# One transfer of 2.75 MB for the load of a unit, issued between the unit's two stores, in place of two half loads

## The chip, the cores and the metric

The kernel runs on one core of a Trainium2 chip. The metric is the device time of one execution in microseconds (us). Five engines take part, each with its own instruction queue: TensorE (PE in the rows, with PEld for its weight loads), VectorE (DVE), ScalarE (ACT), GpSimd (POOL) and SyncE (SP), which here only issues DMA transfers. The transfers run on the core's 16 DMA engines.

## The reference

What is computed is a group normalization, a depthwise 5 x 5 convolution on its result, a gate, and a residual sum, for 32 images of 112 x 112 pixels and 96 channels in float32:

```
B, H, W, CH, N = (32, 112, 112, 96, 5)
g = x.reshape(B, H, W, 32, 3)                 # 32 groups of 3 channels
n = (g - mean) / sqrt(var + 1e-5)             # per image and group
conv = depthwise_conv(n, kernel, 'SAME')      # 5 x 5, one filter per channel
out = x + (conv * alpha + bias) * n + n
```

## The kernel before

The work is cut into 64 units: 32 channel groups, each in two sets of 16 images. A unit's slice of x is 2.75 MB. On the chip it lies on 128 partitions with 21504 bytes each, in one of X_SLOTS = 6 slots of the tile x. A unit has 12 jobs (strips of the image times channels), handled as 6 pairs; three pairs are a half unit, called c = 0 or 1 (CHUNKS = 2).

A unit goes through these stages. SP loads x. VectorE takes statistics of it (`bn_stats`, L230, 16 instructions, one per image). TensorE averages them over partitions (L329), VectorE, ScalarE and GpSimd turn them into a scale and a shift. ScalarE writes the normalized g (L201). TensorE convolves g with weights that ScalarE has scaled (L362, the bulk of its work). VectorE multiplies the convolution's result by g in the gate (L268, one per pair). GpSimd adds this to x in place (L473, one per pair, `pair_added`). SP stores x.

The stages overlap across units. While TensorE convolves unit u, VectorE gates u and takes the statistics of unit u + 3: the first three of their 16 instructions come directly after the gate of pair 0. They wait for both halves of the load. VectorE's program order is fixed by hand, so whatever stands behind these instructions, the next gate among it, waits with them.

SP's program is the part that the change touches. Ahead of the loop it issues the loads of units 0 to 5 and the constants, which are small. Then, for each unit u, it does this for c = 0 and c = 1 in turn: it waits until three more pairs of unit u are added, issues the store of that half (L138), then waits until the same half of unit u - 1 has been stored, and issues the load of that half of unit u + 5 into the slot that has come free (L131). Behind every second unit stands a load of filter taps (L145, 252 KB). All go through one queue, so the DMA engines take them in this order. There are 58 units (6 to 63) whose load is issued in the loop; a load issued in unit u is needed in unit u + 2.

Below, s0(u) and s1(u) are the two stores of unit u, l0(u) and l1(u) the two half loads, and L(u) is the single load of the changed kernel.

Of the kernel before, what the change touches and what calls it, by code (L numbers as in the profile page):

```python
# [27 lines left out]
UNITS = GROUPS * UNITS_PER_GROUP  # L28
# [3 lines left out]
CHUNKS = 2  # L32
CHUNK_JOBS = JOBS // CHUNKS
# [3 lines left out]
X_SLOTS = 6  # L37
# [14 lines left out]
def build(nc, x_in, taps_in, masks_in, alpha_in, bias_in, matrices_in, out):  # L52
# [5 lines left out]
    with ExitStack() as ctx:  # L58
        def sb(name, shape):
            return ctx.enter_context(nc.sbuf_tensor(name, shape, fp32))  # L60

        def sem(name):
            return ctx.enter_context(nc.semaphore(name))

        x = sb("x", [P, X_SLOTS, JOBS, UNIT_IMAGES, PATCHES])
# [29 lines left out]
        scratch = ctx.enter_context(nc.psum_tensor("scratch", [P, 4, 128], fp32))  # L95
        offset_ps = scratch[:, 0, 0:2 * UNIT_IMAGES].rearrange("p (b e) -> p b e", e=2)

        x_loaded = [[sem(f"x_loaded{s}_{c}") for c in range(CHUNKS)] for s in range(X_SLOTS)]
        x_stored = [[sem(f"x_stored{s}_{c}") for c in range(CHUNKS)] for s in range(X_SLOTS)]
        taps_loaded = [sem(f"taps_loaded{s}") for s in range(W_SLOTS)]  # L100
        constants_loaded = sem("constants_loaded")
# [21 lines left out]

        @block.sync
        def _(sp):
            def load(u, c):
                slot, visit = u % X_SLOTS, u // X_SLOTS
                if visit:
                    sp.wait_ge(x_stored[slot][c], visit * 16)
                jobs = slice(c * CHUNK_JOBS, (c + 1) * CHUNK_JOBS)  # L130
                sp.dma_start(x[:, slot, jobs].rearrange("p n b j -> p (n b j)"),  # L131
                             x_in[u, :, c, :]).then_inc(x_loaded[slot][c], 16)

            def store(u, c):
                slot = u % X_SLOTS
                sp.wait_ge(pair_added, u * PAIRS + (c + 1) * CHUNK_PAIRS)
                jobs = slice(c * CHUNK_JOBS, (c + 1) * CHUNK_JOBS)
                sp.dma_start(out[u, :, c, :],  # L138
                             x[:, slot, jobs].rearrange("p n b j -> p (n b j)")
                             ).then_inc(x_stored[slot][c], 16)  # L140

            def load_taps(group):
                if group >= W_SLOTS:
                    sp.wait_ge(weights_ready, group - W_SLOTS + 1)
                sp.dma_start(taps[:, group % W_SLOTS].rearrange("p c e m -> p (c e m)"),  # L145
                             taps_in[group]).then_inc(taps_loaded[group % W_SLOTS], 16)

            for c in range(CHUNKS):
                load(0, c)
            sp.dma_start(matrices[:], matrices_in).then_inc(constants_loaded, 16)  # L150
            sp.dma_start(masks[:], masks_in).then_inc(constants_loaded, 16)  # L151
            sp.dma_start(alpha[:], alpha_in.to_broadcast([P, 1])).then_inc(constants_loaded, 16)
            sp.dma_start(bias[:], bias_in.to_broadcast([P, 1])).then_inc(constants_loaded, 16)
            load_taps(0)
            for u in range(1, X_SLOTS):
                for c in range(CHUNKS):
                    load(u, c)
                if u == 1:
                    load_taps(1)
            for u in range(UNITS):  # L160
                ahead = u + X_SLOTS - 1
                for c in range(CHUNKS):
                    store(u, c)
                    if u >= 1 and ahead < UNITS:
                        load(ahead, c)
                if u % 2 == 0 and u // 2 + 2 < GROUPS:
                    load_taps(u // 2 + 2)
            for slot in range(X_SLOTS):
                visits = (UNITS - slot + X_SLOTS - 1) // X_SLOTS
                for c in range(CHUNKS):  # L170
                    sp.wait_ge(x_stored[slot][c], visits * 16)
# [49 lines left out]
        def _(dve):  # L221
            STEPS = 2

            def statistics(u, images):
                slot = u % X_SLOTS
                for b in images:
                    if b == 0:
                        for c in range(CHUNKS):
                            dve.wait_ge(x_loaded[slot][c], (u // X_SLOTS + 1) * 16)
                    last = nc.vector.bn_stats(moments[:, u % 2, b].rearrange("p e n -> p (e n)"),  # L230
                                              x[:, slot, :, b, :])
                    if b == UNIT_IMAGES - 1:
                        last.then_inc(moments_ready, 1)
# [51 lines left out]
            def first_chain(u):  # L285
                subtract_mean(u)
                square_offsets(u)
                sum_squares(u)

            statistics(0, range(UNIT_IMAGES))  # L290
            statistics(1, range(0, 3))
            first_chain(0)
            statistics(1, range(3, 7))
            invert_root(0)
            statistics(1, range(7, UNIT_IMAGES))
# [300 lines left out]
```

## Time and profile before

| | us |
|---|---|
| median of 3 runs | 955.96 |
| lowest and highest run | 955.76, 956.75 |
| the profiled execution's own time | 958.07 |
| its span | 956.2 |
| TensorE busy | 919.5 (96%) |
| VectorE busy | 889.2 (93%) |
| GpSimd busy | 869.6 (91%) |
| ScalarE busy | 662.5 (69%) |
| granted TensorE clock, mean share | 0.996 |

The profiled execution lies 2.1 us above the median. An engine that is nearly always busy bounds the time only if something else is not pacing it, so the waits and the chain of work that ended last are read beside the table.

### The profile page before, as it was taken

What the parts mean: (1) busy time and instruction counts of PE and PEld (TensorE: products, weight loads), DVE (VectorE), ACT (ScalarE), POOL (GpSimd) and SP (SyncE); (2) the same over time, 40 slices, a digit from 0 to 9 for tenths busy, and PEclk for the clock granted to TensorE, in tenths of its full rate; (3) what the DMA queues carried; (4) which work ended last, traced back from release to release, by engine and by line L of the source; (5) the groups of instructions that cost most, each with busy time, mean ns of one, the idle gap of its engine ahead of it and who ended that gap; (6) DMA issues with size and microseconds to landing.
All of it is one profiled execution on the core that took longest, in us unless ns stands there. A gap on an engine that the chain in (4) does not pass through costs nothing.

```text
span 956.2 us, 32520 instructions
## 1 busy us (share of the span) xinstructions
PE 919.5 (96%) x13824; PEld 738.9 (77%) x13824; DVE 889.2 (93%) x1734; ACT 662.5 (69%) x1306; POOL 869.6 (91%) x716
## 2 busy tenths in 40 slices
PE   0799999999999999999999999999999999999996
PEld 0487788788888788778878888888888868878885
DVE  5799999999999999999999999999999999999953
ACT  1667767766866866876766776776786676686670
POOL 0599999999999999999999999999999999999997
PEclk9999999999999999999999999999999999999998
DMA  8869999999999999999999999999999999999745
GB/s 351 366 241 369 399 402 398 397 399 391 405 406 395 398 399 391 407 403 399 398 394 391 403 399 403 401 395 401 392 403 405 395 390 397 392 401 405 290 196 210
DMA packets 42193, 362.74 MB, mean 379 GB/s; under 512 B 5056, under 2 KB 9280, under 8 KB 9280
## 3 DMA queue, kind: packets, MB, share of 16 engines
q1 hardware_dynamic: 42048, 360.67, 94.7%
q8 instruction: 108, 1.77, 0.7%
q14 instruction: 37, 0.30, 0.1%
HBM read 184.49 MB, written 176.16 MB: 377 GB/s over the span
## 4 chain that ended last, share of the span: by engine, by line
PE 89%; DVE 3%; DMA 3%; POOL 2%; issue 1%; SPq 0%; POOLq 0%; ACT 0%; DVEq 0%
PE conv L362 87%; DMA x<-x_in 3%; PE averages L329 3%; DVE moments L230 2%; POOL x L473 2%; DVE t L268 1%; POOLq L58 0%; ACT L194 0%; DVE moments L249 0%; SPq L131 0%; DVE square_sum L254 0%; POOL newton_a L453 0%; DVE scratch L241 0%; SPq L151 0%; POOL rstd L455 0%
## 5 line engine op out<-in xcount | busy, mean ns | idle before, releaser
L362 PE MATMUL conv<-g,weights 64*64 64x448 f32 (+1 forms) x12288 | 915.3, 449 | 0.0
L362 PEld LDWEIGHTS conv<-g,weights 64*64 64x64 f32 x12288 | 701.6, 133 | 173.8 <-issue 82.5
L473 POOL TENSOR_TENSOR x<-x,t 128x896 f32<-128x896 f32 x384 | 796.7, 2106 | 34.3 <-DVE t L268 34.2
L201 ACT ACTIVATE g<-x,shift,rstd 128x336 f32<-128x336 f32 x1016 | 577.0, 662 | 242.9 <-DVE t L268 239.1
L268 DVE SCALAR_TENSOR_TENSOR t<-conv,bias_plus_one,g 128x896 f32<-128x896 f32 x384 | 433.0, 1128 | 42.5 <-PE conv L362 41.7
L230 DVE BATCH_NORM_STATS2 moments<-x 128x6 f32<-128x336 f32 x1024 | 447.5, 495 | 1.3 <-DMA x<-x_in 1.3
L329 PEld LDWEIGHTS averages<-moments,matrices 64*64 64x64 f32 x1024 | 57.8, 136 | 31.0 <-issue 19.6
L329 PE MATMUL averages<-moments,matrices 64*64 64x16 f32 x1024 | 50.1, 204 | 25.7 <-DVE moments L230 25.6
L183 ACT ACTIVATE weights<-taps,tap_scale 128x504 f32<-128x504 f32 x96 | 61.6, 712 | 0.0
L329 PEld LDWEIGHTS averages<-square_sum,matrices 64*64 64x64 f32 x512 | 42.3, 134 | 3.4 <-DVE square_sum L254 3.0
L329 PE MATMUL averages<-square_sum,matrices 64*64 64x16 f32 x512 | 35.8, 193 | 2.3 <-DVE square_sum L254 2.2
L449 POOL TENSOR_TENSOR newton_a<-minus_half_var,rstd_raw 128x16 f32<-128x16 f32 x64 | 14.2, 222 | 25.7 <-DVE rstd_raw L261 25.7
L453 POOL TENSOR_SCALAR newton_a<-newton_b 128x16 f32<-128x16 f32 x64 | 16.2, 253 | 5.6
L455 POOL TENSOR_TENSOR rstd<-newton_a,rstd_raw 128x16 f32<-128x16 f32 x64 | 14.2, 222 | 5.3
L451 POOL TENSOR_TENSOR newton_b<-newton_a,rstd_raw 128x16 f32<-128x16 f32 x64 | 14.2, 222 | 5.0
L457 POOL TENSOR_TENSOR shift<-neg_mean,rstd 128x16 f32<-128x16 f32 x64 | 14.2, 222 | 5.0
L191 ACT ACTIVATE neg_mean<-averages 128x16 f32<-128x16 f32 x64 | 10.1, 158 | 11.8 <-PE averages L329 11.8
L261 DVE RECIPROCAL rstd_raw<-std 128x16 f32<-128x16 f32 x64 | 15.1, 235 | 2.2 <-ACT std L194 2.2
L194 ACT ACTIVATE std<-averages,eps 128x16 f32<-128x16 f32 x64 | 16.8, 262 | 0.0
L192 ACT ACTIVATE minus_half_var<-averages,minus_half_eps 128x16 f32<-128x16 f32 x64 | 16.6, 259 | 0.0
L254 DVE TENSOR_REDUCE square_sum<-moments 128x16 f32<-128x64 f32 x64 | 14.1, 220 | 2.2
L249 DVE SCALAR_TENSOR_TENSOR moments<-scratch,offset 128x32 f32<-128x32 f32 x64 | 13.0, 204 | 2.2
(15 smaller groups left out, 36.9 us busy)
## 6 DMA issues: line engine op xcount, KB each, us to landing
x<-x_in SPq DMA_DIRECT2D x128, 1344.0 KB, 12.1
out<-x SPq DMA_DIRECT2D x128, 1344.0 KB, 8.9
taps<-taps_in SPq DMA_DIRECT2D x32, 252.0 KB, 11.9
matrices<-matrices_in SPq DMA_DIRECT2D x1, 64.0 KB, 8.1
masks<-masks_in SPq DMA_DIRECT2D x1, 1.5 KB, 8.2
alpha<-alpha_in SPq DMA_DIRECT2D x1, 0.5 KB, 8.4
bias<-bias_in SPq DMA_DIRECT2D x1, 0.5 KB, 9.2
```

The lines of the kernel that those rows point to most:

```text
L183: last = nc.scalar.activation(blocks[:, :, :, 0:MAIN], taps[:, slot], ACT.Copy, scale=tap_scale[:, variant:variant + 1])
L192: nc.scalar.activation(minus_half_var[:], var_ps, ACT.Identity, scale=-0.5, bias=minus_half_eps[:, 0:1])
L194: nc.scalar.activation(std[:], var_ps, ACT.Sqrt, bias=eps[:, 0:1]).then_inc(std_ready, 1)
L201: last = nc.scalar.activation(g[:, u % G_SLOTS, :, b, 1:1 + PATCHES], x[:, u % X_SLOTS, :, b, :], ACT.Identity, scale=rstd[:, u % 2, b:b + ...
L230: last = nc.vector.bn_stats(moments[:, u % 2, b].rearrange("p e n -> p (e n)"), x[:, slot, :, b, :])
L261: nc.vector.reciprocal(rstd_raw[:], std[:]).then_inc(rstd_raw_ready, 1)
L268: nc.vector.scalar_tensor_tensor(t[:, pair % T_SLOTS], conv[pair % PSUM_PAIRS][:, :, :, 0:PATCHES].rearrange("p n b j -> p (n b) j"), bias ...
L329: return nc.tensor.matmul(columns[into * HALF:(into + 1) * HALF], matrices[inputs, matrix, :], values[inputs], start=start, stop=stop)
L362: return nc.tensor.matmul(conv[pair % PSUM_PAIRS][into * HALF:(into + 1) * HALF, j, :, first:last], weights[inputs, u // UNITS_PER_GROUP % ...
L449: nc.gpsimd.tensor_tensor(newton_a[:], minus_half_var[:], rstd_raw[:], ALU.mult).then_inc(pool_step, 1)
L453: nc.gpsimd.tensor_scalar(newton_a[:], newton_b[:], 1.5, None, ALU.add).then_inc(pool_step, 1)
L473: nc.gpsimd.tensor_tensor(xp, xp, tp, ALU.add).then_inc(pair_added, 1)
```

## The change

The two half loads of a unit become one transfer of all 12 jobs, 21504 bytes in a row per partition where there were twice 10752. It stands between the store of the first half and the store of the second half of unit u. Since it fills the whole slot, it waits for both stores of unit u - 1. VectorE waits for one semaphore instead of two. Ahead of the loop the loads of units 0 to 5 are single transfers too.

```diff
             for u in range(UNITS):
                 ahead = u + X_SLOTS - 1
-                for c in range(CHUNKS):
-                    store(u, c)
-                    if u >= 1 and ahead < UNITS:
-                        load(ahead, c)
+                store(u, 0)
+                if u >= 1 and ahead < UNITS:
+                    load(ahead)
+                store(u, 1)
...
-            def load(u, c):
+            def load(u):
                 slot, visit = u % X_SLOTS, u // X_SLOTS
                 if visit:
-                    sp.wait_ge(x_stored[slot][c], visit * 16)
-                jobs = slice(c * CHUNK_JOBS, (c + 1) * CHUNK_JOBS)
-                sp.dma_start(x[:, slot, jobs].rearrange("p n b j -> p (n b j)"),
-                             x_in[u, :, c, :]).then_inc(x_loaded[slot][c], 16)
+                    for c in range(CHUNKS):
+                        sp.wait_ge(x_stored[slot][c], visit * 16)
+                sp.dma_start(x[:, slot].rearrange("p n b j -> p (n b j)"),
+                             x_in[u].rearrange("p c m -> p (c m)")).then_inc(x_loaded[slot], 16)
...
-                        for c in range(CHUNKS):
-                            dve.wait_ge(x_loaded[slot][c], (u // X_SLOTS + 1) * 16)
+                        dve.wait_ge(x_loaded[slot], (u // X_SLOTS + 1) * 16)
```

In SP's queue, units 1 and 2 of the loop, before (128x2688 is a half unit in elements, and the names in brackets are the semaphores waited for):

```order
L138 DMA out<-x 128x2688 [waits pair_added]
L131 DMA x<-x_in 128x2688 [waits x_stored0_0]
L138 DMA out<-x 128x2688 [waits pair_added]
L131 DMA x<-x_in 128x2688 [waits x_stored0_1]
L138 DMA out<-x 128x2688 [waits pair_added]
L131 DMA x<-x_in 128x2688 [waits x_stored1_0]
```

and the same place now:

```order
L138 DMA out<-x 128x2688 [waits pair_added]
L131 DMA x<-x_in 128x5376 [waits x_stored0_1,x_stored0_0]
L138 DMA out<-x 128x2688 [waits pair_added] x2
L131 DMA x<-x_in 128x5376 [waits x_stored1_1,x_stored1_0]
L138 DMA out<-x 128x2688 [waits pair_added]
L145 DMA taps<-taps_in 128x504 [waits weights_ready]
```

The second half of the load has moved ahead of the second store, the first half has gained a wait for the previous unit's second store, and two stores now follow each other between one load and the next.

At the start of SP's program, difference of the two kernels:

```order
-L131 DMA x<-x_in 128x2688 x2
-L150 DMA matrices<-matrices_in 128x128
-L151 DMA masks<-masks_in 128x3
-L152 DMA alpha<-alpha_in 128x1
-L153 DMA bias<-bias_in 128x1
+L131 DMA x<-x_in 128x5376
+L149 DMA matrices<-matrices_in 128x128
+L150 DMA masks<-masks_in 128x3
+L151 DMA alpha<-alpha_in 128x1
+L152 DMA bias<-bias_in 128x1
 L145 DMA taps<-taps_in 128x504
-L131 DMA x<-x_in 128x2688 x2
+L131 DMA x<-x_in 128x5376
```

One issue stands where two stood, ahead of the same constants; the order of the bytes is the same.

## Rows read from the trace of the kernel before

**Rows 1.** The page: engines' busy us with share and instructions; the chain by engine.
```profile
PE 919.5 (96%) x13824; PEld 738.9 (77%) x13824; DVE 889.2 (93%) x1734; ACT 662.5 (69%) x1306; POOL 869.6 (91%) x716
...
PE 89%; DVE 3%; DMA 3%; POOL 2%; issue 1%; SPq 0%; POOLq 0%; ACT 0%; DVEq 0%
```

**Rows 2.** Stretches of the loop: us, five engines' busy us, clock, DMA share, GB/s.
```profile
300.00:450.00 150.00, 150.00 (x2287) 120.77 (x2283) 145.96 (x289) 111.28 (x221) 142.53 (x116) 1.00 1.00 399
750.00:895.00 145.00, 144.62 (x2204) 114.75 (x2200) 139.94 (x273) 104.95 (x208) 137.22 (x112) 1.00 1.00 395
```

**Rows 3.** Waits from 64 to 895 us: total us, times, longest; then SP's, whole span.
```profile
DVE moments L230 <- DMA x<-x_in: 1.1, 2, 0.9
...
SPq L138 <- POOL x L473: 784.9, 128, 32.2
```

**Rows 4.** VectorE in order of time: statistics of units 53, 54, 55 begin (start, us, idle).
```profile
752.18 1.32 DVE L230 BATCH_NORM_STATS2 moments<-x 128x6 f32<-128x336 f32 x3
...
767.37 1.33 DVE L230 BATCH_NORM_STATS2 moments<-x 128x6 f32<-128x336 f32 x3 [0.85 <-DMA x<-x_in]
...
781.20 1.32 DVE L230 BATCH_NORM_STATS2 moments<-x 128x6 f32<-128x336 f32 x3
```

**Rows 5.** The chain that ended last, there: start, us, what.
```profile
753.90 13.02 DMA x<-x_in
```

**Rows 6.** SP's issues in order of time: s0(49), then s1(49) to s1(51).
```profile
745.48 0.34 SPq L138 DMA_DIRECT2D out<-x  x1
...
753.51 0.34 SPq L138 DMA_DIRECT2D out<-x  x1
753.90 0.43 SPq L131 DMA_DIRECT2D x<-x_in  x1
759.69 0.34 SPq L138 DMA_DIRECT2D out<-x  x1
760.08 0.43 SPq L131 DMA_DIRECT2D x<-x_in  x1
767.69 0.34 SPq L138 DMA_DIRECT2D out<-x  x1
768.08 0.44 SPq L131 DMA_DIRECT2D x<-x_in  x1
...
782.75 0.34 SPq L138 DMA_DIRECT2D out<-x  x1
```

**Rows 7.** Issue to landing in us: s1(49), s0(50), l0(55), s1(50), l1(55).
```profile
out<-x SPq DMA_DIRECT2D x1, 1344.0 KB, 8.7
...
out<-x SPq DMA_DIRECT2D x1, 1344.0 KB, 10.2
...
x<-x_in SPq DMA_DIRECT2D x1, 1344.0 KB, 13.0
...
out<-x SPq DMA_DIRECT2D x1, 1344.0 KB, 8.6
...
x<-x_in SPq DMA_DIRECT2D x1, 1344.0 KB, 12.3
```

**Rows 8.** Median landing of loads, 100 to 880 us; nine stores behind the last load.
```profile
x<-x_in SPq DMA_DIRECT2D x110, 1344.0 KB, 12.1
...
DMA to landing us min/median/max: 4.6/4.7/6.8
```

**Rows 9.** The start in order of time: SP's first loads, VectorE's first statistics.
```profile
0.72 0.86 SPq L131 DMA_DIRECT2D x<-x_in  x2
...
12.82 6.64 DVE L230 BATCH_NORM_STATS2 moments<-x 128x6 f32<-128x336 f32 x16
...
19.73 1.33 DVE L230 BATCH_NORM_STATS2 moments<-x 128x6 f32<-128x336 f32 x3 [0.26 <-DMA x<-x_in]
```

**Rows 10.** SP's issues behind the last load: the first stores of units 60 and 61.
```profile
902.51 0.33 SPq L138 DMA_DIRECT2D out<-x  x1
...
916.68 0.33 SPq L138 DMA_DIRECT2D out<-x  x1
```

More of the change, by code:

```diff
@@ L96, in build @@
         offset_ps = scratch[:, 0, 0:2 * UNIT_IMAGES].rearrange("p (b e) -> p b e", e=2)
-        x_loaded = [[sem(f"x_loaded{s}_{c}") for c in range(CHUNKS)] for s in range(X_SLOTS)]
+        x_loaded = [sem(f"x_loaded{s}") for s in range(X_SLOTS)]
         x_stored = [[sem(f"x_stored{s}_{c}") for c in range(CHUNKS)] for s in range(X_SLOTS)]
@@ L146, in load_taps @@
                              taps_in[group]).then_inc(taps_loaded[group % W_SLOTS], 16)
-            for c in range(CHUNKS):
-                load(0, c)
+            load(0)
             sp.dma_start(matrices[:], matrices_in).then_inc(constants_loaded, 16)
@@ L155, in _ @@
             for u in range(1, X_SLOTS):
-                for c in range(CHUNKS):
-                    load(u, c)
+                load(u)
                 if u == 1:
@@ L161, in _ @@
                 ahead = u + X_SLOTS - 1
-                for c in range(CHUNKS):
-                    store(u, c)
-                    if u >= 1 and ahead < UNITS:
-                        load(ahead, c)
+                store(u, 0)
+                if u >= 1 and ahead < UNITS:
+                    load(ahead)
+                store(u, 1)
                 if u % 2 == 0 and u // 2 + 2 < GROUPS:
@@ L227, in statistics @@
                     if b == 0:
-                        for c in range(CHUNKS):
-                            dve.wait_ge(x_loaded[slot][c], (u // X_SLOTS + 1) * 16)
+                        dve.wait_ge(x_loaded[slot], (u // X_SLOTS + 1) * 16)
                     last = nc.vector.bn_stats(moments[:, u % 2, b].rearrange("p e n -> p (e n)"),
```

## The prediction, made before the changed kernel ran

> **What bounds the kernel now.** I read the page first, then the stretches of the loop, then the waits, and last one place in order of time. The page says that the chain of work that ended last is 89% TensorE, and that TensorE is busy for 919.5 us of the span [rows 1]. The stretches say that it never idles in an ordinary part of the loop, 150.00 of 150.00 us, at a full granted clock, with VectorE at 145.96 and GpSimd at 142.53 [rows 2]. The DMA engines are full too: share 1.00 at 399 GB/s [rows 2]. So two things run at their limit side by side, and the question is which one gives the pace. The regular distance between the same store of two neighbouring units is 759.69 - 745.48 = 14.21 us [rows 6]. Behind the last load, where only stores are left and the DMA engines have room, it is 916.68 - 902.51 = 14.17 us [rows 10]. It hardly changes when half of the traffic is gone, so TensorE sets the pace and the transfers keep up with it.
>
> They keep up narrowly. The half load l1(55) is issued at 768.08 and lands 12.3 us later, at 780.4; the statistics that need it start at 781.20 [rows 4, 6, 7]. That is a slack of 0.8 us. The one before, l1(54), was issued at 753.90 and took 13.02 us, to 766.92 [rows 5]; there VectorE stood idle for 0.85 us until it came [rows 4]. Waits of this sort add up to 1.1 us in the whole loop, in two places, and 0.9 of it is this one [rows 3].
>
> Did this wait reach the end? The second stores around it are issued at 753.51, 767.69 and 782.75 [rows 6], so the distances are 14.18 and 15.06. The second is 0.85 us above the regular 14.21, as much as VectorE waited, and TensorE lost 0.38 us as plain idle time in that stretch (144.62 of 145.00), the rest is not visible as idle time, since the ends of matmuls are modelled [rows 2]. I count 0.85 us of this execution as paid for late loads.
>
> **The change part by part.** I follow the queue at unit 50. The single load L(55) may go when both stores of unit 49 have landed: s1(49) was issued at 753.51 and took 8.7 us, so at 762.2 [rows 6, 7]. The first half load was issued at 760.08 before [rows 6]. The first half thus leaves 2.1 us later, and the second half, which left at 768.08, leaves 5.9 us earlier. Since VectorE waits for both halves, only the later one counts, and it gains.
>
> When does L(55) land? Take the queue's backlog as it was. Before, the queue held s0(50), l0(55), s1(50), l1(55) in this order, and s1(50) landed at 767.69 + 8.6 = 776.3 [rows 6, 7]. Now it holds s0(50), L(55), s1(50). Ahead of the end of L(55) stand as many bytes as stood ahead of the end of s1(50), so it lands at about 776.3. It is needed at 781.20 [rows 4], and the slack rises from 0.8 to about 4.9 us. The median half load takes 12.1 us and the late one 13.02 [rows 5, 8]: a lateness of 0.9 us no longer reaches VectorE. **The loop's gain is the 0.85 us, and no more**, because behind the late load stands TensorE's own pace. What is late next is the gate waiting for TensorE.
>
> The added wait sits on SP. Queued behind it is s1(u). L(55) leaves at 762.2, s1(50) is not ready before 767.69 [rows 6], so SP stands free 5.5 us ahead of it, and nobody waits for SP: its 784.9 us of waiting are waits for GpSimd's sums [rows 3]. The taps load behind s1(u) moves forward by the 0.43 us of one issue [rows 6]; by the program these taps are scaled two units later, so nobody is near to waiting for them. What the issue of one transfer with rows of 21504 bytes costs, the trace does not show. A half load costs 0.43 [rows 6]; between 0.43 and twice that, it is hidden by the same 5.5 us. I take 0. If the cover were gone it would be at most 0.43 us later for one store, which only a later load waits for. One semaphore wait fewer on VectorE is worth nothing visible.
>
> Does the added wait let the DMA engines run dry? That is the unknown cost. Between the landing of s1(u-1) and the first bytes of L, the engines have s0(u) to work on. How long is that? l0(55) landed at 760.08 + 13.0 = 773.1 and s0(50), the transfer ahead of it, at 759.69 + 10.2 = 769.9 [rows 6, 7], so a half unit occupies the queue for 3.2 us. The other side is the fixed part of a transfer, from issue to first byte and from last byte to semaphore. A store on an idle queue lands in 4.6 to 4.7 us, and in 6.8 at worst [rows 8]. Less 3.2 of data this leaves 1.4 to 3.6 us. I take 1.5, by the median 4.7, because at this moment the queue holds stores only, as it does in those rows. Then 3.2 - 1.5 = 1.7 us of cover are left, and the DMA engines don't run dry. With the worst value the gap would be 3.6 - 3.2 = 0.4 us per unit.
>
> The Trainium skill speaks against the change here. Its page "DMA: Bandwidth & Descriptors", section "Latency and other measured facts", gives the access latency of HBM as 0.2 us on average and 2 us at high load, and calls it the main part of a transfer's fixed cost of about 2 us. By that, a fixed part measured on an idle queue is too small for a full one: an estimate from the page is 2.0 + 1.8 = 3.8 us, a gap of 0.6 us per unit, and some 30 us in the sum. No row of before separates the fixed part from the backlog on a full queue, so the rule stands as a rival, below.
>
> The start. SP issues two half loads in 0.86 us [rows 9] and now one transfer, so the constants are issued up to 0.43 us earlier, behind the same bytes in the same queue. VectorE's first statistics begin at 12.82 and it later waits 0.26 us for the load of unit 1 [rows 9]. At best this wait goes, -0.26 us; at worst the load of unit 1 comes later by the 0.9 us that one load was seen to be late, +0.9. I take 0, as bytes and order are unchanged. The end is unchanged: the last two stores stand where they stood.
>
> Sum, against the profiled execution's own 958.07 us: -0.85 in the loop, 0 at the start, 0 for SP, so 957.2. The median run is 955.96, 2.1 us shorter, and the three runs spread over 1.0 us, about as much as one late load. How much of the 0.85 us an unprofiled run pays lies between 0 and 0.85. I take two thirds, 0.55: **955.4 us**.
>
> **The rivals.**
>
> *The DMA engines run dry (slower).* If s0(u) is done before the first bytes of L arrive, each unit leaves the queue empty for the difference. For it: the share of 1.00 [rows 2] leaves no room to make this up. Against it: the cover of 1.7 us, and a queue that carries a backlog at this point. It decides from the point where the fixed part exceeds 3.2 us. At the worst row, 0.4 us per unit over 58 units is 23 us, of which the slack of 4.9 us swallows the first part: +18 us, **974 us**.
>
> *The full queue slows more than the loads (faster).* If transfers that alternate less leave the engines a bit faster in every unit, the pace could fall from 14.21 to the 14.17 us seen where no loads run [rows 6, 10]: 0.04 x 58 = 2.3 us and the 0.85 us, so **952.8 us**. Against it: TensorE has no idle time in the loop that the DMA share could explain [rows 2], and a difference of 0.04 us between two units is as large as the scatter of such distances (14.18 and 14.21).
>
> *The change does nothing.* The hardware may take a row of 21504 bytes in pieces and the late loads of the profiled execution may not occur in the others. Then the time stays at **956.0 us**. For it: the runs are 2.1 us shorter than the profiled execution. It differs from my forecast by less than can be measured.
>
> **How the numbers follow.** About 0.2%, 1.9 us, is what a measurement of this kernel can tell from no change. Chances: my forecast 0.66, nothing 0.16, faster rival 0.11, engines dry 0.07. The forecast's own bounds are -0.85 in the loop and -0.26 at the start on one side, 954.8, and +0.9 at the start on the other, 956.9. With the first two cases the range holds 0.82; I let it reach somewhat towards the faster rival, as the pace is read from few distances, and by the scatter of the runs upward: 953.9 to 957.2. Faster by over 0.2% (below 954.05) is the faster rival and a little of the forecast, 0.13. Slower (above 957.87) is the dry queue and 0.02 of surprises at the start, 0.09. Within 0.2%: 0.78.
>
> **What would show it.** In the profile after, loads of 2688 KB, 58 of them in the loop, each issued about 2 us behind the first store of its unit and landing 10 to 15 us later. No wait of VectorE for x in the loop. Statistics every 14.2 us, with no distance of 15. If I am wrong on the queue, the DMA share falls well below 1.00 while VectorE waits for x in unit after unit; if the faster rival holds, the distances are 14.17 throughout. A later first matmul would be the start's term.

## The result, and the profile after

The changed kernel takes **1016.9 us** (median of 4 runs, 1008.5 to 1026.4) where the kernel before takes 956.4 (4 runs, 955.8 to 958.3). The ratio is 1.060, 95% interval 1.057 to 1.063. The run of 1026.4 us counts as a slow execution and is not in the ratio. The prediction was 955.4 us with a range up to 957.2. Some 60 us are lost, about 1.04 us in each of the 58 units that have a load in the loop.

The page of the changed kernel (engines' busy us with share and instructions; the chain by engine) answers to [rows 1].

```profile
PE 942.1 (92%) x13824; PEld 654.2 (64%) x13824; DVE 889.2 (87%) x1734; ACT 663.7 (65%) x1306; POOL 873.1 (86%) x716
...
DMA 74%; PE 16%; DVE 4%; POOL 3%; SPq 2%; issue 1%; POOLq 0%; ACT 0%
```

The chain has changed hands: 74% transfers instead of 89% TensorE. The stretches of the loop (columns as in [rows 2]) say the same.

```profile
300.00:450.00 150.00, 143.56 (x2136) 98.03 (x2129) 133.44 (x259) 99.81 (x198) 131.97 (x109) 1.00 0.97 367
750.00:895.00 145.00, 138.16 (x2043) 89.94 (x2039) 130.38 (x257) 95.94 (x191) 127.22 (x105) 1.00 0.97 367
```

TensorE idles 6.4 of 150 us where it idled none, at the full granted clock. The DMA engines move 367 GB/s instead of 399 and yet show a share of 0.97. The waits (total us, times, longest), from 64 to 895 us, stand against [rows 3]: first VectorE, then SP.

```profile
DVE moments L227 <- DMA x<-x_in: 69.5, 42, 3.3
...
SPq L130 <- DMA out<-x: 563.5, 53, 12.9
```

VectorE waits for x 42 times instead of twice, 69.5 us instead of 1.1. The wait that the change adds is paid 53 times at some 10.6 us each. I had forecast 2. Why, the chain that ended last shows in order of time (start, us, what; L131 issues the load), in a stretch that repeats:

```profile
297.06 13.83 DMA out<-x
...
310.95 0.34 SPq L131
...
311.34 14.89 DMA out<-x
...
326.30 0.34 SPq L131
...
326.69 15.13 DMA out<-x
...
341.88 0.34 SPq L131
```

This is a closed circle, and no computing engine is in it. s1 is issued at 311.34 and lands 14.89 us later, at 326.23. Until then SP holds the next single load back. It goes at 326.30, the next s1 directly behind it at 326.69, and that one needs 15.13 us again. From one s1 to the next it takes 14.28, 15.35 and 15.58 us (issues at 297.06, 311.34, 326.69 and 342.27). The landings (issue to landing, us) of three transfers that follow each other in the queue, s0 issued at 300.51, L at 310.95 and s1 at 311.34, say what the 15 us are:

```profile
out<-x SPq DMA_DIRECT2D x1, 1344.0 KB, 15.2
...
x<-x_in SPq DMA_DIRECT2D x1, 2688.0 KB, 12.0
...
out<-x SPq DMA_DIRECT2D x1, 1344.0 KB, 14.9
```

s0 lands at 315.74, L at 322.98, s1 at 326.23; the s1 before landed at 310.89. So between two landings of s1 the queue moves a load of filter taps (issued at 297.53, landed at 311.54) and s0 in 4.85 us, L in 7.24 and s1 in 3.25: a whole unit of traffic, one piece behind the other, 15.3 us. Before, s1(49) landed 8.7 us after its issue [rows 7], with only the half load l0 between s0 and it.

### The profile page after: what moved, and what is told of

Same layout as the page of the kernel before. It is cut to its first block, busy times and chain, and to the rows that moved or that the text cites. A ratio compares the mean times of both kernels' runs of the same rounds, so it can differ in the third digit from the quotient of the medians.

```text
span 1020.0 us, 32450 instructions
## 1 busy us (share of the span) xinstructions
PE 942.1 (92%) x13824; PEld 654.2 (64%) x13824; DVE 889.2 (87%) x1734; ACT 663.7 (65%) x1306; POOL 873.1 (86%) x716
## 3 DMA queue, kind: packets, MB, share of 16 engines
q1 hardware_dynamic: 32832, 360.66, 92.9%
## 4 chain that ended last, share of the span: by engine, by line
DMA 74%; PE 16%; DVE 4%; POOL 3%; SPq 2%; issue 1%; POOLq 0%; ACT 0%
DMA out<-x 66%; PE conv L359 15%; DMA x<-x_in 7%; POOL x L470 2%; DVE moments L227 2%; SPq L131 1%; DVE t L265 1%; DMA bias<-bias_in 1%; PE averages L326 1%; POOLq L58 0%; ACT L192 0%; DVE moments L246 0%; SPq L151 0%; DVE square_sum L251 0%; SPq L130 0%
## 5 line engine op out<-in xcount | busy, mean ns | idle before, releaser
L359 PE MATMUL conv<-g,weights 64*64 64x448 f32 (+1 forms) x12288 | 933.5, 450 | 0.0
L359 PEld LDWEIGHTS conv<-g,weights 64*64 64x64 f32 x12288 | 610.3, 133 | 259.9 <-issue 171.8
L326 PEld LDWEIGHTS averages<-square_sum,matrices 64*64 64x64 f32 x512 | 33.8, 134 | 62.4 <-DVE square_sum L251 61.7
L189 ACT ACTIVATE neg_mean<-averages 128x16 f32<-128x16 f32 x64 | 10.4, 163 | 17.5 <-PE averages L326 17.2
L450 POOL TENSOR_SCALAR newton_a<-newton_b 128x16 f32<-128x16 f32 x64 | 16.2, 254 | 5.6
L452 POOL TENSOR_TENSOR rstd<-newton_a,rstd_raw 128x16 f32<-128x16 f32 x64 | 14.3, 223 | 5.4
L448 POOL TENSOR_TENSOR newton_b<-newton_a,rstd_raw 128x16 f32<-128x16 f32 x64 | 14.3, 223 | 5.0
L454 POOL TENSOR_TENSOR shift<-neg_mean,rstd 128x16 f32<-128x16 f32 x64 | 14.3, 223 | 5.0
L258 DVE RECIPROCAL rstd_raw<-std 128x16 f32<-128x16 f32 x64 | 15.1, 236 | 2.2 <-ACT std L192 2.2
L251 DVE TENSOR_REDUCE square_sum<-moments 128x16 f32<-128x64 f32 x64 | 14.1, 220 | 2.2
## 6 DMA issues: line engine op xcount, KB each, us to landing
out<-x SPq DMA_DIRECT2D x128, 1344.0 KB, 14.9
```

The costliest lines, as they stand in the source:

```text
L258: nc.vector.reciprocal(rstd_raw[:], std[:]).then_inc(rstd_raw_ready, 1)
L326: return nc.tensor.matmul(columns[into * HALF:(into + 1) * HALF], matrices[inputs, matrix, :], values[inputs], start=start, stop=stop)
L359: return nc.tensor.matmul(conv[pair % PSUM_PAIRS][into * HALF:(into + 1) * HALF, j, :, first:last], weights[inputs, u // UNITS_PER_GROUP % ...
L450: nc.gpsimd.tensor_scalar(newton_a[:], newton_b[:], 1.5, None, ALU.add).then_inc(pool_step, 1)
```

## The experiments

Theory A: the long rows of the single load are slow. Theory B: the added wait lets the DMA engines run dry. The first four kernels take the change apart.

**Halves in the changed place.** From the changed kernel, two half loads in place of the single one, at the same place behind the same waits.

```diff
-                sp.dma_start(x[:, slot].rearrange("p n b j -> p (n b j)"),
-                             x_in[u].rearrange("p c m -> p (c m)")).then_inc(x_loaded[slot], 16)
+                for c in range(CHUNKS):
+                    jobs = slice(c * CHUNK_JOBS, (c + 1) * CHUNK_JOBS)
+                    sp.dma_start(x[:, slot, jobs].rearrange("p n b j -> p (n b j)"),
+                                 x_in[u, :, c, :]).then_inc(x_loaded[slot], 16)
```

> Two half loads (10752 bytes per partition each) back to back at the changed kernel's place, behind both waits; only the row length and the number of transfers go back. Theory A (long rows: load packets of 21504 bytes took 1007 ns on average beside stores and about 800 alone, so the DMA engines fall behind): the time returns to about 956 us, 960 at most. Theory B (the wait: the load waits for the second store of the unit before, and the next second store stands behind the load, so load and store run in a serial loop): stays at 1010 to 1020 us.

Measured 1019.0 us, ratio 1.066 (1.060 to 1.073). Two transfers lose as much at this place as one, so the size of the transfer does not explain the loss.

**The single load behind both stores.** From the changed kernel; the wait is long satisfied there.

```diff
                 store(u, 0)
+                store(u, 1)
                 if u >= 1 and ahead < UNITS:
                     load(ahead)
-                store(u, 1)
```

> The single transfer of 2.75 MB stands behind both stores of the unit, so that the store that it waits for is a whole unit old and the wait ends at once; the row length stays at 21504 bytes. Theory A (long rows): still slow, 1000 to 1020 us. Theory B (the wait): 956 to 962 us, a little over before at most because the first half leaves 8 us later.

Measured 1003.2 us, ratio 1.0485 (1.047 to 1.050). SP no longer waits for a store, and still 46 us are lost. The stretch of the loop (columns as above):

```profile
300.00:450.00 150.00, 146.06 (x2168) 96.73 (x2163) 138.15 (x272) 103.97 (x207) 135.62 (x111) 1.00 1.00 378
```

A share of 1.00 and only 378 GB/s, or 5.64 MB / 378 GB/s = 14.9 us per unit (360.66 MB go through the queue for 64 units).

**The wait alone.** From the kernel before, where l0 now also waits for the s1 of the unit done, as the single load does.

```diff
                 if visit:
-                    sp.wait_ge(x_stored[slot][c], visit * 16)
+                    for stored in x_stored[slot]:
+                        sp.wait_ge(stored, visit * 16)
```

> The kernel before with one thing added: the first half load waits for both stores of the unit before. Theory A (long rows): 956 us. Theory B (the wait): the first half leaves 2 us later in each unit, the DMA engines lose that time where they have none to spare, 970 us or more.

Measured 956.8 us, ratio 0.9997 (0.9988 to 1.0006): nothing. SP's waits, 64 to 895 us, here and then in the first experiment:

```profile
SPq L130 <- DMA out<-x: 99.9, 55, 3.0
```

```profile
SPq L130 <- DMA out<-x: 568.9, 53, 13.6
```

Here is the wait of 2 us that I had forecast, 99.9 / 55 = 1.8, and it is free, as forecast. The two kernels have the same wait for l0 and the same transfers. They differ in one thing: where l1 stands, behind s1 here, ahead of it there. With the whole load ahead of s1 the wait is 10.7 us, and 62 us are lost.

**Halves behind both stores.** From the kernel before: both stores, then `load(ahead)`, which issues both half loads back to back. Neither long rows nor a wait that holds.

```diff
-                for c in range(CHUNKS):
-                    store(u, c)
-                    if u >= 1 and ahead < UNITS:
-                        load(ahead, c)
+                store(u, 0)
+                store(u, 1)
+                if u >= 1 and ahead < UNITS:
+                    load(ahead)
```

> Two half loads back to back behind both stores of the unit: neither the long rows nor a wait that holds. Both theories: 956 to 962 us. A time near 1000 would say that the place of the load, not its rows nor its wait, is what costs.

Measured 1001.5 us, ratio 1.0465 (1.045 to 1.048). Theory A is gone, and B as I had put it. What costs is the order of the pieces in the queue: s, s, load costs some 45 us, s, load, s some 60.

### Do the computing engines slow the transfers?

In the kernel with the single load behind both stores a part of the DMA packets took up to twice as long as the rest, twice per unit, at about the same places of the computation. So there were two new theories. H1: the order of the kinds costs the DMA engines time by itself. H2: engines at work on SBUF slow them.

**Transfers alone, a full queue.** No computing; each store waits for its unit's load. Once in the order of before, once as s, s, load.

```diff
             def store(u, c):
                 slot = u % X_SLOTS
-                sp.wait_ge(pair_added, u * PAIRS + (c + 1) * CHUNK_PAIRS)
+                for half in x_loaded[slot]:
+                    sp.wait_ge(half, (u // X_SLOTS + 1) * 16)
...
-        @block.scalar
...
```

> All computing is left out: no statistics, convolution, gate or sum, x goes back as it came; only SP's transfers are left, in the order of the kernel before (store, load, store, load of half units), each store waiting for its unit's load alone. It measures what the queue can do in that order. Theory H1 (the order of kinds costs the DMA engines time by itself): 395 to 400 GB/s between the first store and the last load as in the kernel before, some 905 to 920 us in all for the 362 MB. Theory H2 (the transfers are slowed by what the engines do on SBUF at the same time): about 425 GB/s, the rate outside the dips, some 855 to 865 us. Either way this is the base for the next run.

> The same with all computing left out, in the order of the second experiment (both half-unit stores, then the whole load). H1: slower than the alternating order by about 5% (377 GB/s, some 960 us). H2: the same time as the alternating order within 1%, since nothing computes.

Measured 851.5 and 850.5 us. Two stretches of the first and of the second (us, GpSimd busy, clock, DMA share, GB/s):

```profile
300.00:450.00 150.00, 0.00 (x0) 1.00 1.01 429
```

```profile
300.00:450.00 150.00, 0.00 (x0) 1.00 1.01 430
```

With a queue that is always full the order costs nothing: H1 as I had put it falls. A unit's 5.64 MB need 13.1 us at this rate, less than TensorE's 14.2.

**Shorter statistics.** From the single load behind both stores, with the statistics of eight images cut to 2 of 12 jobs.

```diff
                     last = nc.vector.bn_stats(moments[:, u % 2, b].rearrange("p e n -> p (e n)"),
-                                              x[:, slot, :, b, :])
+                                              x[:, slot, 0:2 if b in (5, 6, 7, 8, 12, 13, 14, 15) else JOBS, b, :])
```

> The single load behind both stores (1003 us in its experiment), and of the statistics of images 5 to 8 and 12 to 15 only 2 of 12 jobs are read: that part of the mean and variance is left out. These are the two places with four statistics instructions in a row, at which the rate of the transfers fell in the traces. H1: about 1003 us, VectorE merely waits longer for x. H2: the dips shrink, the rate rises from 378 towards 400 GB/s and the time falls to 950 to 975 us.

> The same with the other eight images' statistics cut short (0 to 4 and 9 to 11), and those at the two places of the dips read in full. H1: about 1003 us as well. H2 with the places as the cause: about 1003 us, the dips stay. If all statistics slow the transfers alike, this falls as far as the run before it.

Measured 995.6 us (ratio 1.041) and 982.8 us (1.028), so the images at the suspected places were worth less than the others. Neither theory had said that. A VectorE with less to do also catches up faster after a late load, so these two runs settle nothing.

**One engine at a time, then two and three.** GpSimd keeps time with its sums of zeros and small additions, and 16 units each run with nothing beside it, ScalarE, VectorE or TensorE (then ScalarE and VectorE, and so on).

```diff
+STAGES = ((), ("ACT",), ("DVE",), ("PE",))
...
+            for u in range(UNITS):
+                if not on("DVE", u):
+                    continue
+                far = u + 3
+                for p, images in enumerate(((0, 3), (3, 5), (5, 9), (9, 12), (12, 16), (16, 16))):
+                    gate(u, p)
+                    if far < UNITS:
+                        statistics(far, range(*images))
```

> What is computed is left out: the transfers of a unit stay in the order of the second experiment (two half-unit stores, then the whole load), GpSimd paces them with its six additions of zeros into x and two additions beside it per unit, about 14.6 us a unit, and beside that there run, for 16 units each: nothing; ScalarE's 16 normalizations; VectorE's 16 statistics and 6 gates; TensorE's matmuls (12 full-width ones per pair, all on zeros). Theory H2 (engines at work on SBUF slow the transfers): the first stage shows packets at 0.40 and 0.80 us throughout, and the stage of the guilty engine shows dips to 250 to 350 GB/s once or twice per unit. Theory H3 (a queue that is paced instead of always full slows by itself): the dips stand in the first stage already. If no single engine is enough, all four stages are free of dips or nearly so.

> The same, with 16 units each of: ScalarE and VectorE; ScalarE and TensorE; VectorE and TensorE; all three. What is computed is left out here too. H2: dips wherever the guilty engine, or the guilty pair, is at work, and in the last stage dips as in the second experiment (some 378 GB/s in the mean if the queue stays behind). H3: dips in every stage alike.

The four stages of the first kernel (us, TensorE, its weight loads, VectorE, ScalarE, GpSimd, clock, DMA share, GB/s):

```profile
60.00:210.00 150.00, 0.00 (x0) 0.00 (x0) 0.00 (x0) 0.00 (x0) 150.00 (x89) 1.00 1.01 417
280.00:430.00 150.00, 0.00 (x0) 0.00 (x0) 0.00 (x0) 99.68 (x176) 150.00 (x89) 1.00 1.01 412
500.00:650.00 150.00, 0.00 (x0) 0.00 (x0) 133.85 (x228) 0.00 (x0) 141.45 (x82) 1.00 1.00 387
720.00:870.00 150.00, 150.00 (x1584) 71.75 (x1580) 0.00 (x0) 0.00 (x0) 150.00 (x89) 1.00 1.00 405
```

That looks like a verdict against VectorE, and it is none. In its stage the clock itself is slower (82 instructions of GpSimd instead of 89), since VectorE waits for loads (10 times, 16.2 us); fewer bytes were asked for. Whether the loads were late because of VectorE, or VectorE's wait delayed the next loads, the stage can't tell. The second kernel has the same fault: with VectorE and TensorE together the units became some 18 us long (310 GB/s), the DMA share 0.81, and nothing can be told from it.

**A clock that touches no SBUF.** VectorE clears PSUM to keep time, nothing else runs. Four stages; the clock by itself came out at 12.6, 14.1, 15.6 and 17.1 us per unit, and the second stage was still working off the backlog of the first. Once as s, s, load, once in the order of before.

```diff
+            for pair in range(UNITS * PAIRS):
...
+                for n in range(PSUM_PAIRS):
...
+                    last = nc.vector.memset(conv[n][:].rearrange("p a b j -> p (a b j)")[:, 0:columns], 0.0)
...
+                nc.vector.memset(scratch[:, 0, 0:1], 0.0).then_inc(pair_added, 1)
```

> Nothing is computed and no engine touches the buffers in SBUF: VectorE only clears PSUM to keep time, and after every sixth of a unit it counts the semaphore on which the stores wait. Order of the second experiment (two half-unit stores, then the whole load); four stages of 16 units, paced at about 12.5, 13.7, 14.9 and 16.1 us per unit (the DMA engines alone need 13.1). Theory H2 (work on SBUF slows the transfers): packets at 0.40 and 0.80 us in every stage, and in the slower stages the DMA engines stand idle, a share of 0.95, 0.88 and 0.81. Theory H3 (the stretched packets are what a queue looks like that is paced by its issues): in the slower stages the same dips at a share near 1.00, with no engine at work on SBUF.

> The same in the order of the kernel before (store, load, store, load of half units). H2: packets at full speed and idle DMA engines here too. H3: dips here too, in the slower stages; if the order matters to the DMA engines by itself, they are shallower here, and the stage of 13.7 us per unit keeps its pace here and not in the grouped order.

Measured 970.5 and 971.7 us, one run each. The first kernel, its second to fourth stage, then two short stretches within the third (us, VectorE, GpSimd, clock, DMA share, GB/s):

```profile
260.00:430.00 170.00, 143.25 (x290) 0.00 (x0) 1.00 1.01 430
500.00:650.00 150.00, 125.71 (x231) 0.00 (x0) 1.00 0.97 363
730.00:900.00 170.00, 141.93 (x239) 0.00 (x0) 1.00 0.86 327
...
573.50:575.50 2.00, 1.59 (x5) 0.00 (x0) 1.00 0.98 258
561.50:564.00 2.50, 2.13 (x4) 0.00 (x0) 1.00 1.01 428
```

No engine is at work on SBUF, and the slow places are there, 258 GB/s with all DMA engines busy. In the third stage the DMA engines are busy for 0.97 x 15.6 = 15.1 us per unit, with bytes that need 13.1 in a full queue; the other order gives 366 GB/s at 0.97, no better. (The 363 GB/s are the clock's pace; what is new is the busy time.) So **H2 falls** as the explanation of the slow places: a queue that is fed by a clock keeps the DMA engines busy longer than a full one, by up to 2 us per unit, with no engine at work on SBUF. That engines at work add nothing is not tested by this. The Trainium skill says in its page "SBUF — State Buffer", section "SBUF: two separate sides", that a transfer is not slowed by a computing engine; this trace fits that, as it has slow places (258 GB/s) without one. What in the queue makes them, no run here shows. That the queue is nearly empty there is not enough: in the changed kernel one of them, 251 GB/s from 319 to 321 us, falls into the move of L, with s1 (issued at 311.34) and the next s0 (316.27) already queued behind.

**The three orders without any computing.** The same clock, and before each unit VectorE waits for the load of the unit three ahead, as the statistics do. The orders: as before, s, s, load, and as changed. The clock was meant to be 14.2 us per unit and came out at 12.6, so these runs show how fast each order can go when the computing is a little faster than in the kernel.

```diff
+                if pair % PAIRS == 0:
+                    for v in range(4) if u == 0 else range(u + 3, min(u + 4, UNITS)):
+                        dve.wait_ge(x_loaded[v % X_SLOTS], (v // X_SLOTS + 1) * 16)
```

> Nothing is computed and no engine touches the buffers in SBUF: VectorE clears PSUM as a clock, 14.2 us for the six steps of a unit (6.2 for the first three, 8.0 for the last three), releases the stores after the third and the sixth step, and before each unit waits for the load of the unit three ahead, as the statistics do. Order of the kernel before. Queue theory (H3): the clock is hardly ever held up, about 14.2 us per unit, as in the kernel before, some 930 to 960 us in all. If computing is needed to slow the queue (H2): also 14.2 us per unit.

> The same in the order of the second experiment (two stores, then the whole load). H3: the clock is held up by loads that land late, 14.6 to 15.0 us per unit, some 25 to 50 us above the alternating order in all (the kernel: 47). H2: 14.2 us per unit, the same time as the alternating order.

> The same in the order of the changed kernel (store, whole load, store, with the load waiting for the unit done two half units before). H3: held up more, 14.8 to 15.4 us per unit, some 40 to 75 us above the alternating order (the kernel: 60). H2: 14.2 us per unit.

Measured 887.0, 943.4 and 1005.2 us, one run each. A stretch of each, in this order (columns as above):

```profile
450.00:600.00 150.00, 121.75 (x272) 0.00 (x0) 1.00 1.01 422
```

```profile
450.00:600.00 150.00, 113.07 (x252) 0.00 (x0) 1.00 1.00 394
```

```profile
300.00:450.00 150.00, 104.59 (x234) 0.00 (x0) 1.00 0.96 362
```

5.64 MB at these rates are 13.4, 14.3 and 15.6 us per unit. This is the answer. The order of before can go faster than TensorE's 14.2 us, so TensorE hides it. The changed order needs 15.6 here and 5.64 MB / 367 GB/s = 15.4 in the whole kernel, so the transfers and the waits that tie them together account for all that it loses, with no engine at work on SBUF.

The order s, s, load needs 14.3 here and 14.9 in the kernel. Why, the chain that ended last shows for the single load behind both stores (start, us, what):

```profile
312.03 14.81 DMA x<-x_in
...
338.11 4.12 POOL x L470 x2
...
342.69 14.08 DMA x<-x_in
```

This order closes a circle too, and half of it is computing. The load goes behind GpSimd's last sum of a unit and lands 14.81 us later; only then the statistics begin, and a unit of computing later GpSimd's last sum, done at 342.23, releases the load after next. That makes 30.66 us for two units. In the run without computing the chain has the same form (its loads land 15.4 to 15.9 us after their issue), with the clock of 12.6 us in place of the unit of computing, 14.2 us at TensorE's pace. So 14.3 is not what the transfers alone need. The 1.6 us that the shorter clock saves in two units are 0.8 per unit, an estimate, where 0.6 are to be explained.

**Loads one store earlier.** What would help a queue like this is the opposite: keep the halves, keep them apart, and issue each one earlier. From the kernel before:

```diff
                 for c in range(CHUNKS):
-                    store(u, c)
                     if u >= 1 and ahead < UNITS:
                         load(ahead, c)
+                    store(u, c)
```

> Everything is computed, from the kernel before: each half-unit load is issued ahead of the store it stood behind, so about 7 us earlier, and stays between two stores. Queue theory: issues stay spread over the unit and the loads land earlier than they are needed, so the 0.85 us of late loads in the kernel before goes: 955 to 956.5 us, no slower. If any load that has to wait for a store just issued (here the store of 8 us before, so some 1 to 2 us) starts the loop of the changed kernel: 965 us or more.

Measured 955.8 us (10 runs, 955.1 to 956.6) against 956.8 (13 runs), ratio 0.9989, interval 0.9979 to 0.9998. Its chain and a stretch of its loop:

```profile
PE 96%; DMA 1%; DVE 1%; SPq 0%; POOLq 0%; POOL 0%; ACT 0%; issue 0%; DVEq 0%
```

```profile
300.00:450.00 150.00, 150.00 (x2282) 122.32 (x2278) 146.10 (x287) 110.38 (x219) 142.44 (x119) 1.00 1.00 400
```

VectorE has no wait for x left in the loop, and the 1.0 us is about what the late loads cost [rows 4, 5]. It beats both kernels, the one before by an amount at the edge of what can be measured. The chain is TensorE's for 96% now, and no load holds it up in the loop.

## Why the prediction was wrong

- **What bounds the kernel before: right.** TensorE paces at 14.2 us. That the transfers keep up "narrowly" was right too: on their own they need 13.4 in this order.
- **The step that failed: "s1(49) was issued at 753.51 and took 8.7 us, so at 762.2".** I took the landing of the store that the load waits for from the trace of before. But the change puts a whole load ahead of every later s1. The s1 of the first six units land 5.2, 10.2, 10.3, 11.4, 13.1 and 14.8 us after their issue, and near 15 it stays (14.89 in the chain above). From the second on each stands behind a load, and that load leaves later and later behind its s0: 0.4 us at 62.84, 4.2 at 95.01, 10.4 at 310.95. Only the first of them, which has no load ahead of it, is within my 8.7. I followed the queue for one unit, where the new order closes a circle over two. I used the right rule one sentence later, for the landing of L (as many bytes ahead of it as ahead of s1 before), and did not ask what then stands ahead of s1.
- **"Only the later half counts, and it gains": wrong with it.** L was to leave 5.9 us ahead of the old l1. In the changed kernel it leaves about 10 us behind s0, not 2, and VectorE waits for it 42 times.
- **SP's wait is free: wrong here, right by itself.** With the wait alone SP waits 1.8 us and nothing is lost. The cover of 5.5 us was counted against a wait of 2; the wait is 10.6, and s1 itself is then held back, since it stands behind the load on SP.
- **"Does the added wait let the DMA engines run dry?": no, and yes.** The share is 0.97, so they hardly stand idle; but a circle that holds each byte of a unit once can't go faster than the sum of its pieces, 4.85 + 7.24 + 3.25 us. At the rate of the full queue its bytes would take 13.1 us, less than TensorE's 14.2, and the circle would cost nothing; it costs because they took 15.3. The rival had the right place (between the landing of s1 and the first bytes of L) and 974 us; its cover of 3.2 us of s0 was there, its price was not, for it lacked the circle. I gave it 0.07. The fixed part that I weighed (1.4 to 3.6 us, and 3.8 as an estimate from the Trainium skill's page "DMA: Bandwidth & Descriptors", section "Latency and other measured facts") is of the size that is lost per unit in the circle, 15.3 - 13.1 = 2.2 us. No run separates it from the slow places of the queue.
- **As many bytes ahead, so the same landing: wrong.** I took the backlog as it was and 3.2 us per half unit as fixed. s, s, load with the very same transfers runs at 378 GB/s instead of 399. The faster rival (a fuller grouping leaves the engines faster) had the sign wrong there, and in a full queue there is no difference (429 and 430 GB/s).
- **The size of the transfer: no effect, as assumed.** Two loads or one at the same place take 1019.0 against 1016.9 us, and 1001.5 against 1003.2, within the spread of the runs. The Trainium skill's page "SBUF — State Buffer", section "The DMA setup-cost knee", advises to join transfers into the largest single one; at these sizes no run here shows a gain from it.
- **The loop's gain of 0.85 us: not in this kernel.** The loads issued one store earlier give 1.0 us, near that size.
- **The start: 0, right to 0.2 us.** The first convolution begins at 31.85 us where it began at 31.65.

## What to carry to other kernels

When a wait on a landing is added, take the landing from the queue as the change leaves it, and follow the queue until the same transfer comes round again: if the awaited store stands behind the load that the wait releases, the period is the sum of all that goes through once. Where the DMA engines are nearly full, the spread of the issues over the period matters more than the size of a transfer; before joining or grouping transfers, ask what each issue then waits for and how soon behind it the data is needed. A rate and a share that were read under one order are not the queue's limit under another.

## What the runs showed of the hardware that I had not expected

The same 5.64 MB per unit keep the DMA engines busy for 13.1 us in a queue that is always full (430 GB/s) and for 15.1 us in one that is fed by a clock of 15.6 us (363 GB/s at a share of 0.97), with 258 GB/s at a share of 0.98 in a stretch of 2 us and no engine at work on SBUF. In the changed kernel it is the load that stretches: by the trace's packet records from 150 to 850 us, a load packet of 21504 bytes takes 1008 ns on average and 800 in the full queue, a store packet of 10752 bytes 407 and 404. So a share of 1.00 does not say that the DMA engines are at their limit: in the kernel before it stood beside 399 GB/s, and the order of before alone can run at 422. I first took the slow places for contention with VectorE, by the stage at 387 GB/s, and that stage does not show it.
